# Two adaLN layers (dilated attention, fp6 FFN, Mamba, recurrence) in one kernel: another order of the opening loads, spare TensorE products, second maxima and gate rows moved

## The edit

The diff does five things. The query, key, value and output weights and the bias rows are issued by SyncE instead of ScalarE, in a new order among the other loads, with semaphores of their own for the query, key and FFN weights. On TensorE the query products of the first head stand in front of the first modulation rows. `pe_idle(n)` is new: it issues n products of 512 columns into a bank that nobody reads then, at four places (4, 4, 1 and 3 products). On VectorE the maxima and sums of the second scores stand in front of the quantisation of the FFN weights, and the gate row GB0 in front of the first maxima. The gate rows GA1 and GB1 stand behind VectorE's half of the third norm.

```diff
--- before.py
+++ after.py
@@ -110,7 +110,7 @@
 
 
 
-LOADS = ["cin_in", "wmodc_in", "wmod0_in", "wo_in", "ffn_in", "cpw_in", "wmod1_in", "small_in", "qk_in", "attn_in", "ssm_in",
+LOADS = ["cin_in", "wmodc_in", "wmod0_in", "wo_in", "ffn_in", "cpw_in", "wmod1_in", "small_in", "wn_in", "wq_in", "wk_in", "attn_in", "ssm_in",
          "rest_in", "xin", "xrow_in", "rowmod_in", "gate1_in", "dtx_in"]
 STORES = ["ffn_out", "mod_out", "px_out", "xr_out", "bc_out"]
 START = ["consts", "ident", "mask_step", "silu_c", "modcol_mm", "modcol", "modT", "modrow_mm", "modrow",
@@ -331,11 +331,17 @@
             sp.dma_start(cTin[:], d["cT"]).then_inc(S.cin_in, 16)
 
             sp.dma_start(wm[:, 0, :, 0:2 * E], d["wmod"][:, 0, :, 0:2 * E]).then_inc(S.wmodc_in, 16)
+
             sp.wait_ge(S.xin, 32)
-            sp.dma_start(wm[:, 0, :, 2 * E:6 * E], d["wmod"][:, 0, :, 2 * E:6 * E]).then_inc(S.wmod0_in, 16)
             sp.dma_start(vecs[:, 0:40], d["vecs"]).then_inc(S.small_in, 16)
             sp.dma_start(negA[:], d["A_log"]).then_inc(S.small_in, 16)
-            sp.dma_start(wn.rearrange("p (j e) -> p j e", e=E), d["ffn_w"]).then_inc(S.small_in, 16)
+            sp.dma_start(wqT[:], d["wqT"]).then_inc(S.wq_in, 16)
+            sp.dma_start(wm[:, 0, :, 2 * E:6 * E], d["wmod"][:, 0, :, 2 * E:6 * E]).then_inc(S.wmod0_in, 16)
+            sp.dma_start(wkT[:], d["wkT"]).then_inc(S.wk_in, 16)
+            sp.dma_start(wvT[:], d["wvT"]).then_inc(S.attn_in, 16)
+            sp.dma_start(wn.rearrange("p (j e) -> p j e", e=E), d["ffn_w"]).then_inc(S.wn_in, 16)
+            sp.dma_start(woT[:], d["woT"]).then_inc(S.attn_in, 16)
+            sp.dma_start(bias_rows[:], d["bias_rows"].rearrange("(o a) e -> o a e", o=1).broadcast_to([P, 3, E])).then_inc(S.attn_in, 16)
             sp.dma_start(xrows[0], half_rows(0)).then_inc(S.xrow_in, 16)
             sp.dma_start(wm[:, 1, :, :], d["wmod"][:, 1, :, :]).then_inc(S.wmod1_in, 16)
             sp.dma_start(inw[:], d["inw"]).then_inc(S.ssm_in, 16)
@@ -473,6 +479,12 @@
                                   start=(k == 0), stop=(k == KE - 1))
             x.then_inc(S.modrow_mm, 1)
 
+        def pe_idle(n):
+
+            for _ in range(n):
+                pe.matmul(ps[:, 3, :], identF[:], wqT[:, 0:2, :, :].rearrange("p h k v -> p (h k v)"), start=True, stop=True,
+                          skip_group_check=True)
+
         def pe_first():
 
             yield ATTEND
@@ -483,11 +495,12 @@
             pe.wait_ge(ln["ln1"].hn, 2)
             pe_transposes(hn1, 0, X0, ln["ln1"].mm)
             pe_transposes(hn1, 1, X1, ln["ln1"].mm)
+            pe.wait_ge(S.wq_in, 16)
+            pe.wait_ge(ln["ln1"].out, 2)
+            pe_heads(wqT, 0, X0, S.q_mm)
             pe.wait_ge(S.wmod0_in, 16)
             pe_modulation_rows(0, 1)
-            pe.wait_ge(S.qk_in, 32)
-            pe.wait_ge(ln["ln1"].out, 2)
-            pe_heads(wqT, 0, X0, S.q_mm)
+            pe.wait_ge(S.wk_in, 16)
             pe_heads(wkT, 0, X1, S.k_mm)
             pe_modulation_rows(1, 2)
             pe_heads(wqT, 1, Y, S.q_mm)
@@ -525,6 +538,7 @@
 
             pe.matmul(ps[:, Y, :], identF[:], wqT[:, 0:2, :, :].rearrange("p h k v -> p (h k v)"), start=True, stop=True,
                       skip_group_check=True).then_inc(S.sums_open, 1)
+            pe_idle(4)
             yield CHANNELS
             pe.wait_ge(S.q_step, NQUANT)
             pe.wait_ge(S.res0, 2)
@@ -534,10 +548,12 @@
             pe.wait_ge(S.xdT, 2)
             pe_ffn(0)
             pe_ffn(1)
+            pe_idle(4)
             pe.wait_ge(ln["ln3"].hn, 2)
             pe.wait_ge(S.res1, 2)
             pe_transposes(hn3, 0, X0, ln["ln3"].mm)
             pe_transposes(hn3, 1, X1, ln["ln3"].mm)
+            pe_idle(1)
             yield CONVOLVE
             pe.wait_ge(S.ssm_in, 32)
             pe.wait_ge(ln["ln3"].out, 2)
@@ -549,6 +565,7 @@
             pe.wait_ge(S.halved, 4)
             pe.wait_ge(S.modcol, 2)
             pe.wait_ge(S.modrow, 3)
+            pe_idle(3)
 
 
             for p in (0, 2):
@@ -885,12 +902,6 @@
             yield ATTEND
             act.wait_ge(S.cin_in, 16)
             act.activation(cTin[:], cTin[:], ACT.Silu).then_inc(S.silu_c, 1)
-            act.wait_ge(S.xin, 32)
-            act.dma_start(wqT[:], d["wqT"]).then_inc(S.qk_in, 16)
-            act.dma_start(wkT[:], d["wkT"]).then_inc(S.qk_in, 16)
-            act.dma_start(wvT[:], d["wvT"]).then_inc(S.attn_in, 16)
-            act.dma_start(woT[:], d["woT"]).then_inc(S.attn_in, 16)
-            act.dma_start(bias_rows[:], d["bias_rows"].rearrange("(o a) e -> o a e", o=1).broadcast_to([P, 3, E])).then_inc(S.attn_in, 16)
 
             act.wait_ge(ln["ln1"].nb, 1)
             act_ln_rows("ln1", hn1, xin, 0, 2)
@@ -898,7 +909,7 @@
             act.wait_ge(S.modT, 1)
             act.wait_ge(ln["ln1"].mm, 1)
             act_ln_cols("ln1", hB1, X0, 0, 0, 0, True)
-            act.wait_ge(S.small_in, 48)
+            act.wait_ge(S.small_in, 32)
             act.activation(negA[:], negA[:], ACT.Exp).then_inc(S.negA, 1)
             act.wait_ge(S.q_mm, 1)
             act.activation(qT[:, 0, :], ps[:, X0, :], ACT.Copy, scale=NORM).then_inc(S.q_ev, 1)
@@ -1416,15 +1427,15 @@
             dve.wait_ge(S.negA, 1)
             dve.tensor_scalar(negA[:], negA[:], -1.0, -LEAST, ALU.mult, ALU.min).then_inc(S.negA, 1)
             dve_rows(1, 2)
-            dve_smax(0, 1, 0)
             dve.wait_ge(S.modrow, 2)
             dve.tensor_scalar(modr[:, CB0, :], modr[:, CB0, :], 1.0, None, ALU.add).then_inc(S.modrow_step, 1)
             dve_gate_row(GB0, 5)
+            dve_smax(0, 1, 0)
             dve_rsum(0, 1)
-            dve.wait_ge(S.small_in, 48)
-            yield from dve_quantise(v32(wn), v32(wqd), 2 * E // BLOCK, v32(wscr), S.wq_step, 0, [ATTEND] * 6)
             dve_smax(1, 2, X0)
             dve_rsum(1, 2)
+            dve.wait_ge(S.wn_in, 16)
+            yield from dve_quantise(v32(wn), v32(wqd), 2 * E // BLOCK, v32(wscr), S.wq_step, 0, [ATTEND] * 6)
             dve.memset(xb[:, :, 0:TAPS - 1], 0.0).then_inc(S.pad, 1)
             for k in range(KE):
                 dve.tensor_copy(cT[:, k, :], vec("c0", k).broadcast_to([P, T])).then_inc(S.c0, 1)
@@ -1455,15 +1466,15 @@
             dve_moments("ln3", 0)
             dve_eps("ln3", 0)
             dve_ln_rows("ln3", hn3, xrows[0], 0)
+            dve.wait_ge(S.modT, 3)
+            dve.wait_ge(ln["ln3"].mm, 2)
+            dve_ln_cols("ln3", hB3, X1, 1, 4, 0, False)
             dve.wait_ge(S.modrow, 3)
             dve_gate_row(GA1, 9)
             dve_gate_row(GB1, 13)
 
             dve.wait_ge(S.modrow_step, 17)
             dve.tensor_scalar(modr[:, GA1, :], modr[:, GA1, :], 0.5, None, ALU.mult).then_inc(S.modrow_step, 1)
-            dve.wait_ge(S.modT, 3)
-            dve.wait_ge(ln["ln3"].mm, 2)
-            dve_ln_cols("ln3", hB3, X1, 1, 4, 0, False)
             yield CONVOLVE
             for tap in range(TAPS - 1):
                 for kd in (0, 1):
@@ -1739,7 +1750,7 @@
                 pool.wait_ge(S.mask_step, 1 + 4 * step)
                 pool_mask(step)
 
-            pool.wait_ge(S.small_in, 48)
+            pool.wait_ge(S.small_in, 32)
             pool.tensor_scalar(vecs[:, VEC["D"]:VEC["D"] + 8], vecs[:, VEC["D"]:VEC["D"] + 8], 0.5, None, ALU.mult).then_inc(S.halved, 1)
             pool.wait_ge(S.rowmod_in, 16)
             pool.wait_ge(S.attn_in, 48)
```

## The program it belongs to

```python
mod = (_silu(L0_c) @ L0_wmod).reshape(L0_c.shape[0], 6, 1, -1)
sa, ca, ga, sb, cb, gb = (mod[:, 0], mod[:, 1], mod[:, 2], mod[:, 3], mod[:, 4], mod[:, 5])
ga = (2 * (ga >= 0) - 1) * jnp.maximum(jnp.abs(ga), 0.25)
gb = (2 * (gb >= 0) - 1) * jnp.maximum(jnp.abs(gb), 0.25)
h = _layernorm(x, axis=-1) * (1 + ca) + sa
x = x + ga * _L0_attn_ref(h, L0_attn_Wk, L0_attn_Wq, L0_attn_Wv, L0_attn_W_out, L0_attn_b_out)
h = _layernorm(x, axis=-1) * (1 + cb) + sb
x = x + gb * _L0_ffn_ref(h, L0_ffn_weight, L0_ffn_bias)      # both operands rounded to fp6 blocks
...
h = _layernorm(x, axis=-1) * (1 + ca) + sa                   # third norm, with layer 1's mod
x = x + ga * _L1_attn_ref(h, ...)     # Mamba: in_proj, causal conv of 4 taps, silu, x_proj, softplus, scan
h = _layernorm(x, axis=-1) * (1 + cb) + sb
x = x + gb * _L1_ffn_ref(h, ...)      # recurrence with gates f, i, c and output o
```

## Where the time went without the edit

| | |
|---|---|
| median of 3 runs | 1291.03 us (1289.36 to 1291.39) |
| the profiled execution | 1291.45 us, its span 1290.1 us |
| mean granted TensorE clock | 0.968 |
| busy: PE, DVE, ACT, POOL | 89%, 91%, 61%, 76% |
| DMA | 313.87 MB, 243 GB/s in the mean |

### Its profile

One profiled execution on the slowest core, in us unless ns is written; L12 is line 12 of the kernel. 1 busy time (PEld: TensorE's weight loads), 2 busy tenths in 40 slices (PEclk: granted clock), 3 DMA queues, 4 the chain that ended last, 5 costly groups with the idle time before them and its releaser, 6 DMA issues.

```text
span 1290.1 us, 12503 instructions
## 1 busy us (share of the span) xinstructions
PE 1144.3 (89%) x3574; PEld 640.0 (50%) x3574; DVE 1172.5 (91%) x1161; ACT 781.7 (61%) x1447; POOL 981.8 (76%) x713
## 2 busy tenths in 40 slices
PE   6767967898899989998999899998999898789896
PEld 4533523474447543673447543673447443444454
DVE  3666899999999999999999999999999999999987
ACT  2226645856667657855767657865776666645532
POOL 3213795889879897989878997989878996976852
PEclk9778988999999999999999999999999999899999
DMA  6406567775768678876769687876868676899922
GB/s 252 139 5 220 209 226 258 282 261 213 250 227 303 235 251 290 288 259 224 251 227 308 213 281 277 299 251 212 265 219 302 219 270 219 303 322 345 371 88 98
DMA packets 92309, 313.87 MB, mean 243 GB/s; under 512 B 10432, under 2 KB 15680, under 8 KB 91984
## 3 DMA queue, kind: packets, MB, share of 16 engines
q1 hardware_dynamic: 89216, 303.77, 68.1%
q10 hardware_dynamic: 3024, 9.31, 2.0%
HBM read 301.73 MB, written 11.31 MB: 243 GB/s over the span
## 4 chain that ended last, share of the span: by engine, by line
PE 40%; DVE 28%; POOL 12%; issue 9%; ACT 6%; DMA 4%; DVEq 0%; SPq 0%; POOLq 0%; ACTq 0%
DVE ps L1667 15%; PE ps L857 14%; POOL arena L1894 6%; PE ps L568 5%; DVE ps L1390 4%; PE ps L791 4%; DVE arena L1673 3%; PE ps L576 3%; DMA arena<-bc_scratch 2%; PE ps L695 2%; PE ps L703 2%; PE ps L711 2%; PE ps L718 2%; PE ps L600 1%; DVE stats_before L1271 1%
## 5 line engine op out<-in xcount | busy, mean ns | idle before, releaser
L1894 POOL TENSOR_TENSOR arena<-arena 128x1024 f32<-128x1024 f32 x255 | 600.2, 2361 | 157.3 <-PE ps L857 126.1
L1667 DVE TENSOR_TENSOR_SCAN ps<-ps,arena 128x1024 f32<-128x1024 f32 (+1 forms) x257 | 585.8, 2280 | 24.6 <-ACT ps L1236 15.8
L857 PE MATMUL ps<-arena,identF 128*128 128x512 f32 x1024 | 485.4, 605 | 47.2 <-DVE arena L1673 28.3
L1236 ACT ACTIVATE ps<-arena,negA 128x512 f32<-128x512 f32 x512 | 333.0, 683 | 87.4 <-DVE arena L1673 82.5
L857 PEld LDWEIGHTS ps<-arena,identF 128*128 128x128 f32 x1024 | 190.9, 194 | 267.6 <-issue 203.0
L1673 DVE TENSOR_TENSOR arena<-ps,arena 128x1024 f32<-128x1024 f32 x256 | 311.8, 1218 | 5.7
L872 ACT ACTIVATE arena<-arena,rnln 128x256 f32<-128x256 f32 x120 | 63.0, 589 | 50.9 <-POOL rnln L1700 37.6
L614 PE MATMUL ps<-arena,inw 128*128 128x512 f32 x128 | 62.5, 635 | 20.0 <-ACT arena L881 9.6
L1390 DVE SCALAR_TENSOR_TENSOR ps<-arena,vecs,ps 128x512 f32<-128x512 f32 x96 | 64.8, 747 | 5.9 <-ACT ps L985 5.9
L695 PE MATMUL ps<-arena,inw 128*128 128x512 f32 x128 | 61.1, 600 | 3.3 <-DVE arena L1554 3.3
L881 ACT ACTIVATE arena<-ps,modT 128x512 f32<-128x512 f32 x45 | 54.1, 1267 | 13.9 <-PE ps L454 13.5
(11 more groups left out here) (220 smaller groups left out, 1675.9 us busy)
## 6 DMA issues: line engine op xcount, KB each, us to landing
arena<-bc_scratch SPq DMA_DIRECT2D x511, 512.0 KB, 5.0
arena<-in_x SPq DMA_DIRECT2D x16, 256.0 KB, 6.7
arena<-in_x SPq DMA_DIRECT2D x8, 512.0 KB, 8.1
xr_scratch<-arena SPq DMA_DIRECT2D x6, 512.0 KB, 6.6
px_scratch<-arena SPq DMA_DIRECT2D x6, 512.0 KB, 7.0
out_x<-arena SPq DMA_DIRECT2D x5, 512.0 KB, 2.6
arena<-bc_scratch SPq DMA_DIRECT2D x9, 256.0 KB, 3.6
rowmod<-mod_scratch SPq DMA_DIRECT2D x4, 512.0 KB, 8.7
```

The costliest lines, as they stand in the source:

```text
L857: x = pe.matmul(ps[:, Y, :], identF[:], inp[:, m % RING, q, :], start=False, stop=(i == BLOCK_STEPS - 1 and q == 1), skip_group_check=True)
L1236: x = act.activation(ps[:, 2 * (m % 2) + q, :], dt[:, kd, :], ACT.Exp, scale=negA[:, kd, 2 * i + q:2 * i + q + 1])
L1667: x = dve.tensor_tensor_scan(states, states, inp[:, m % RING, q, :].rearrange("p q t -> p (q t)"), 0.0, ALU.mult, ALU.add)
L1894: x = pool.tensor_tensor(inp[:, m % RING, :, :], u[:, kd:kd + 1, :].broadcast_to([P, 2, TH]), b_at[:, m % 3, :, :], ALU.mult)
```

## On the chip

New time over old: 0.9958, so close to no change.

| | before | changed |
|---|---|---|
| median of 6 runs each | 1290.95 us (1288.97 to 1293.08) | 1285.57 us (1283.52 to 1286.59) |
| ratio | | 0.9958, 95% interval 0.9945 to 0.9971 |
| the profiled execution's span | 1290.1 us | 1282.2 us |
| mean granted TensorE clock | 0.968 | 0.977 |
| start of the first scan step in the trace | 107.52 us | 101.65 us |

The changed kernel is 5.4 us faster in this comparison. A later one, of 12 runs of the changed kernel and 35 of the kernel before, gave 1285.44 us (1283.54 to 1289.39) against 1287.32 (1283.21 to 1291.28), ratio 0.9992 (0.998 to 1.0005). The changed kernel repeats; the kernel before is what moved, by 3.6 us, and why is not shown. So the size of the gain is 5.4 us in one comparison; in the other it is 1.9 us by the medians and 1.0 us by the ratio, not clear of zero.

A forecast was written before the change was run, and what follows sets the result against it. VectorE fills the scan steps, so time saved on the opening chain, the first 108 us, should reach the end almost whole. Terms 1.1 + 2.2 + 0.9 + 1.3 = 5.5 us off give 1285.5 us, range 1282.8 to 1289.4.

The forecast's parts named there:

- The loads and the query products: Opening: query weights issued first and query products before the modulation rows let TensorE begin at about 14.1, not 15.17: 1.1 us off.
- The second maxima: Second scores' maxima, moved earlier on VectorE, lie beside a busy TensorE: counted as no gain.
- The FFN at the fast clock: Four spares fill 3.6 us of the pause before the FFN; transposes and FFN records run fast: 2.9 us, counted at 2.2.
- The third norm: VectorE's normalisation, which started at 80.55 behind the gate rows though transposes end at 79.6, starts earlier: 0.9 us off.
- The channel products: After the third norm: earlier and fast, four records 1.7 us quicker, but gate rows precede VectorE's first tap: counted 1.3 us.
- The other side of the forecast: Clock stays low, spares overrun both pauses, later gate rows hold up the first taps: about 1292 us; slower given 0.05.

## Looking back

### Why the prediction was right in its sum, in part by luck, and wrong in one of its terms

The prediction added four gains: 1.1 us for query products in front of the modulation rows, 2.2 for an FFN at the fast clock, 0.9 for the third norm freed of the gate rows, 1.3 for earlier and faster channel products. That made 5.5, 1285.5 us; the kernel took 1285.57, 5.4 us less than before.

**The main cause** is the spare products behind the FFN, behind the third norm's transposes and in front of the x-projection, which keep TensorE's clock up. With every spare taken out of the changed kernel it took 1289.2 us, beside 1285.4 for the changed kernel on the same chip, 3.8 us; with only the four in front of the FFN taken out it took 1284.4, so the gain is with the later ones. Which of these eight are needed was not tried apart. With the spares alone added to the kernel before the median was 1284.2 beside 1287.3, with a ratio (0.9973 to 1.0005) that is not clear of 1 by itself. The traces show the means: sixteen channel records in 7.1 us in every trace with those spares and in 8.8 to 9.5 in every trace without. The x-projection stayed fast in all kernels with spares, and fell to half rate (3.6 us for its first four records instead of 1.9) in both traces that had the new order complete and no spares. The granted clock of all runs, not of the traced ones alone, says the same: in the mean 0.976 in the 12 later runs of the changed kernel and 0.975 in those with the spares alone, against 0.9715 in the 35 of the kernel before and 0.970 in the 12 of the new order without spares.

**The loads and the query products: right in size.** TensorE began at 13.9 to 14.5 us in the traces with the new order and at 15.2 and 15.7 in the two with the old. The first scores began at 26.5 in the mean of eight traces against 27.7 in the mean of two, 1.2 us. But this gain can't be seen in the times: with the new order of loads and query products alone the kernel took 1289.75 us, beside 1287.73 for the kernel before. The whole new order without spares was even slower than the kernel before, 1289.2 beside 1287.3 us (ratio 1.0004 to 1.0036); its two traces show the clock falling ahead of the x-projection, which it didn't in the one trace of the kernel before. Why the order alone gains nothing stays open.

**The second maxima: right to count nothing.** From the first scores to the second half of the attended values it took 12.9 us in all ten traces, with these maxima in front of the quantisation of the FFN weights or behind it. In that time TensorE worked through the products of the values and the first attended values, and in the changed kernel ScalarE's next step waited 1.5 us for these.

**The FFN at the fast clock: the step that failed.** It was to give 2.2 us, by four spare products in front of the FFN that leave 2 us of the pause in which TensorE stood there. The FFN's records went only from 5.82 to 5.54 us, and the eight transposes ahead stayed at 1.97. What the step had wrong was the length of the pause. In the kernel before, TensorE's work ahead of it ran at half rate for the most part; in the changed kernel it ran at the fast rate (the eight modulation rows in 1.89 us instead of 3.58, the 32 records of modulation columns in 3.63 instead of 4.70), and so TensorE was done earlier against VectorE's chain. With these four spares taken out the pause is 8.9 us. With them it was 5.4, just what it had been in the kernel before (5.5), so that they gained nothing: the FFN takes 5.58 us without them. With nine of them, which left 1.1 us of pause, the eight transposes took 1.09 us, the FFN 3.69, and the kernel 1282.8 us. So the mechanism was right, and the place of the spares in time was not. Whether a pause of 2 us would have been short enough was not tried; one of 3.8 us, in the kernel with the spares alone, was not.

**The third norm: right.** 0.9 us was said; with the gate rows put back the stretch from the third norm's transposes to the first scan step takes 27.5 us instead of 26.5.

**The channel products: a little too small.** 1.3 us was said. The whole stretch from the third norm's transposes to the first scan step went from 29.3 to 26.5 us. With the spares but the gate rows at their old place it is 27.5, so about 1.0 of these 2.8 is the gate rows' and 1.9 the clock's. And the spares did more than that: with the new order but no spares the stretch takes 31.4 to 32.1 us. That the clock could fall in front of the x-projection was not foreseen at all.

**The other side of the forecast** had the clock stay low and the spares overrun the pauses. It did not happen: four spares took 3.6 us in every trace that has them. Its overruns of 1.3 and 2 us are also too small for its own case: four products at 1.8 us are 7.2, which overruns pauses of 5.5 and 4.7 us by 1.7 and 2.5.

**What filled the place of the FFN's 2.2 us** was in part no gain of the change, and that the sum came out within 0.1 us is in part luck. Of the 7.9 us between the two spans, 2.7 were there at VectorE's first addition of the attention's output, 0.4 arose from there to the third norm's transposes, 2.8 from there to the scan, and 2.0 behind its start. Of the first 2.7, some 1.2 are the loads'. The rest is the clock of one execution: a kernel with the old order, the same program as the kernel before up to there, had its first addition at 44.8 us instead of 47.9, and the changed kernel without its spares had it at 43.35 in one trace and 47.10 in the other. As for the last 2.0, the part from the scan's start to the end was 1180.2 to 1180.8 us in the five traces that had both the new order and the spares behind the FFN, and 1182.2 to 1184.5 in the other five. So it may belong to the change, though the diff touches nothing there; what sets it stays open. By the later comparison, 1.9 us instead of 5.4, the sum of 5.5 was too large; the runs don't settle which of the two sizes is the change's own.

### What to carry to other kernels

A spare product is worth something only if the pause that is left when TensorE resumes is short enough; work out its place with the rates that hold once the clock is up, and count from the end of the pause backwards. In front of the FFN, pauses of 3.8, 5.4, 7.2 and 8.9 us all had the transposes behind them at half rate; one of 1.1 us did not. Four products behind the last useful one did nothing, nine that reached to 1.1 us of the resumption gained 2.7 us at the next stretch. Where two traces of one program differ by 2 us or more before the point in question, compare stretches that begin behind that difference, and not absolute times.

### What the runs showed of the hardware

The granted clock steps between half (1.2 GHz) and full (2.4 GHz): 0.50 and 1.00 stand in the stretches, and the same eight products took 3.58 and 1.89 us. It fell in the pause between the channel products and the x-projection, 3.3 us long in the changed kernel without its spares and 3.3 in the kernel before, in the first and not in the second; so a pause of one length may or may not cost the clock. What TensorE had done before differed: its channel products had been at half rate longer (9.40 us against 8.98). Whether that is the reason is not shown. The Trainium skill, "TensorE: Matmul & The Clock Gate", section "What's actually happening", says that "the default state is throttled, and activity releases the throttle", and gives these two levels. The traces agree: the changed kernel's first four query records took 3.42 us, and the four key records behind the next products 1.98.

It also fell while TensorE was busy. In the kernel before, the first of these stretches holds the end of the output products and modulation columns (records of 4 columns each), the second more of these columns, four transposes and the eight modulation rows:

```profile
48.20:51.40 3.20, 3.20 (x27) 3.14 (x25) 3.06 (x12) 0.00 (x0) 0.00 (x0) 1.00 0.12 30
51.60:58.20 6.60, 6.60 (x23) 3.71 (x23) 4.76 (x7) 1.69 (x3) 1.20 (x2) 0.50 0.60 174
```

TensorE is busy all the time in both, at a clock of 1.00 in the first and 0.50 in the second, where the eight row records took 3.58 us.

The record of the clock is not to be trusted at the start of an execution. In the changed kernel this stretch reads 1.00:

```profile
14.40:17.80 3.40, 3.31 (x4) 1.17 (x4) 0.00 (x0) 0.71 (x2) 0.56 (x2) 1.00 1.04 413
```

yet the four query records in it took 3.42 us, and the four key records of the same size 1.98 us at 19.66. The same page of the Trainium skill, section "Seeing it yourself", warns that the clock's events in a trace can be unreliable on this chip; the trace agrees, and the durations of records of one size are the better measure.

The same program varies in the time to its first addition, by 3.8 us in the two traces of the changed kernel without its spares (43.35 and 47.10) and by 1.8 in those of the changed kernel (45.24 and 47.01). In the changed kernel the query products begin within 0.5 us of each other in the two; what differs is where in the work the rate changes. The first modulation rows took 1.89 us in the first and 2.71 in the second, and the second half of the attended values 1.13 against 1.93, because the clock had fallen a little earlier in the work. What decides when it falls is not shown.
